# A third split block in three of four chunks, and x in one buffer instead of two

## The diff under test

Chunks 0, 1 and 2 of each pair get a third split block (block 9 of 0 to 11); its low part is made on DVE, in a new `third_low`, after the transpose of unit 2k + 5. ACT's `probs_high` and `values_high` widen by that block. `x_sb` becomes a single buffer: x of pair p is loaded after the store of pair p - 1, at the first chunk of pair p + 1, and no longer at the second chunk of pair p.

```diff
+    SPLITS = (3, 3, 3, 2)
+    SPLIT = max(SPLITS)
     PLAIN = BLOCKS - SPLIT
+    PAIRED = BLOCKS - 2
...
-        values_hi = sb("values_hi", [P, CHUNKS, SPLIT, P], F32R)
+        values_hi = sb("values_hi", [P, sum(SPLITS), P], F32R)
...
-        x_sb = sb("x_sb", [P, 2, 2, P], F32)
+        x_sb = sb("x_sb", [P, 2, P], F32)
...
             def load_x(p):
-                if p >= 2:
-                    sp.wait_ge(out_stored[p % 2], 16 * (p // 2))
-                sp.dma_start(x_sb[:, p % 2, :, :], rows_of(x, p)).then_inc(x_landed[p % 2], 16)
+                if p:
+                    sp.wait_ge(out_stored, 16 * p)
+                sp.dma_start(x_sb[:, :, :], rows_of(x, p)).then_inc(x_landed, 16)
...
             for k in range(ALL_CHUNKS):
                 p, c = divmod(k, CHUNKS)
                 move(k)
                 if 0 <= k - 1 and k - 1 + SLOTS < ALL_CHUNKS:
                     load_adj(k - 1 + SLOTS)
                 if c == 0 and p >= 2:
                     store(p - 2)
                 if c == 0 and p + 2 < PAIRS:
                     load_xt(p + 2)
-                if c == 1 and p >= 2:
-                    load_x(p)
+                if c == 0 and p >= 2:
+                    load_x(p - 1)
...
-                    if b < PLAIN:
+                    if b < plain(k):
                         ...
-                    if b == PLAIN:
+                    if b == plain(k) and k < CHUNKS:
+                        pe.wait_ge(values_ready, k + 1)
+                    if b == PAIRED:
                         pe.wait_ge(probs_ready, k + 1)
-                        if k < CHUNKS:
-                            pe.wait_ge(values_ready, k + 1)
+                    elif b < PAIRED:
+                        pe.wait_ge(third_probs_ready, thirds(k) + 1)
...
+            def third_low(k):
+                dve.wait_ge(probs_hi_ready, k + 1)
+                nc.vector.tensor_tensor(split_columns(cols_lo, k, PLAIN, PAIRED),
+                                        split_columns(cols_of, k, PLAIN, PAIRED),
+                                        high_parts(k, PLAIN, PAIRED).bitcast(F32),
+                                        ALU.subtract).then_inc(third_probs_ready, 1)
...
                 turn_blocks(g)
+                if g % 2 and g >= 5 and SPLITS[(g // 2 - 2) % CHUNKS] > 2:
+                    third_low(g // 2 - 2)
```

More of the change, by code:

```diff
@@ L43, in gnn_attention_norm @@
     CHUNK_STEPS = BLOCKS // 2
-    SPLIT = 2
+    SPLITS = (3, 3, 3, 2)
+    SPLIT = max(SPLITS)
     PLAIN = BLOCKS - SPLIT
+    PAIRED = BLOCKS - 2
     STEPS = CHUNKS * CHUNK_STEPS
@@ L143, in gnn_attention_norm @@
         xt_landed = [sem(f"xt_landed{i}") for i in range(2)]
-        x_landed = [sem(f"x_landed{i}") for i in range(2)]
-        out_stored = [sem(f"out_stored{i}") for i in range(2)]
+        x_landed = sem("x_landed")
+        out_stored = sem("out_stored")
         consts_ready = sem("consts_ready")
@@ L168, in gnn_attention_norm @@
         probs_ready = sem("probs_ready")
+        third_probs_ready = sem("third_probs_ready")
         denom_ready = sem("denom_ready")
@@ L190, in quadrant, with split_columns, plain, values_high_parts @@
             return ring[a * Q : (a + 1) * Q, k % SLOTS, :, c * PART : (c + 1) * PART].bitcast(F32)
-        def split_columns(cols, k):
-            return cols[:, k % TURNED, :, :, PLAIN * Q :].rearrange("p t a m -> p (t a) m")
+        def split_columns(cols, k, first, end=BLOCKS):
+            return cols[:, k % TURNED, :, :, first * Q : end * Q].rearrange("p t a m -> p (t a) m")
+        def plain(k):
+            return BLOCKS - SPLITS[k % CHUNKS]
+        def values_high_parts(i):
+            return values_hi[:, sum(SPLITS[:i]) : sum(SPLITS[: i + 1]), :]
+        def high_parts(k, first, end=BLOCKS):
+            return probs_hi[:, :, (first - PLAIN) * Q : (end - PLAIN) * Q]
+        def thirds(k):
+            return k // CHUNKS * sum(n > 2 for n in SPLITS) + sum(n > 2 for n in SPLITS[: k % CHUNKS])
         def turned(k, a, c):
@@ L239, in store @@
                 sp.wait_ge(normed, p + 1)
-                sp.dma_start(rows_of(out, p), x_sb[:, p % 2, :, :]).then_inc(out_stored[p % 2], 16)
+                sp.dma_start(rows_of(out, p), x_sb[:, :, :]).then_inc(out_stored, 16)
             sp.dma_start(weight_sb, weight_t).then_inc(weight_landed, 16)
@@ L261, in _ @@
             load_x(0)
-            load_x(1)
             for k in range(ALL_CHUNKS):
@@ L271, in _ @@
                     load_xt(p + 2)
-                if c == 1 and p >= 2:
-                    load_x(p)
+                if c == 0 and p >= 2:
+                    load_x(p - 1)
             store(PAIRS - 2)
+            load_x(PAIRS - 1)
             store(PAIRS - 1)
-            for i in range(2):
-                sp.wait_ge(out_stored[i], 16 * (PAIRS // 2))
+            sp.wait_ge(out_stored, 16 * PAIRS)
         @block.tensor
@@ L332, in sum_values @@
                         continue
-                    if b == PLAIN:
+                    if b == plain(k) and k < CHUNKS:
+                        pe.wait_ge(values_ready, k + 1)
+                    if b == PAIRED:
                         pe.wait_ge(probs_ready, k + 1)
-                        if k < CHUNKS:
-                            pe.wait_ge(values_ready, k + 1)
-                    n = b - PLAIN
-                    v_hi = values_hi[:, k % CHUNKS, n, :]
+                    elif b < PAIRED:
+                        pe.wait_ge(third_probs_ready, thirds(k) + 1)
+                    v_hi = values_high_parts(k % CHUNKS)[:, b - plain(k), :]
                     v_lo = values_lo[:, k % CHUNKS, b, :]
-                    p_hi = probs_hi[:, :, n * Q : (n + 1) * Q]
-                    p_lo = split_columns(cols_lo, k)[:, :, n * Q : (n + 1) * Q]
+                    p_hi = high_parts(k, b, b + 1)
+                    p_lo = split_columns(cols_lo, k, b, b + 1)
                     pe.matmul(to, v_hi, p_hi, start=first, stop=False)
@@ L408, in values_high @@
                 act.wait_ge(values_landed[i], 16 * 4)
-                nc.scalar.activation(values_hi[:, i, :, :], values_sb[:, i, PLAIN:, :],
+                nc.scalar.activation(values_high_parts(i), values_sb[:, i, plain(i) :, :],
                                      ACT.Copy).then_inc(values_hi_ready, 1)
@@ L420, in probs_high @@
                     act.wait_ge(steps_summed, CHUNK_STEPS * k)
-                nc.scalar.activation(probs_hi[:, :, :], split_columns(cols_of, k), ACT.Copy).then_inc(probs_hi_ready, 1)
+                nc.scalar.activation(high_parts(k, plain(k)), split_columns(cols_of, k, plain(k)),
+                                     ACT.Copy).then_inc(probs_hi_ready, 1)
             for h in range(3):
@@ L483, in values_low @@
                 dve.wait_ge(values_hi_ready, i + 1)
-                nc.vector.tensor_tensor(values_lo[:, i, PLAIN:, :], values_sb[:, i, PLAIN:, :],
-                                        values_hi[:, i, :, :].bitcast(F32), ALU.subtract).then_inc(values_ready, 1)
+                nc.vector.tensor_tensor(values_lo[:, i, plain(i) :, :], values_sb[:, i, plain(i) :, :],
+                                        values_high_parts(i).bitcast(F32), ALU.subtract).then_inc(values_ready, 1)
+            def third_low(k):
[4 more added lines that the diff above has]
+                                        ALU.subtract).then_inc(third_probs_ready, 1)
             def copy_sum(p):
@@ L504, in add_rows @@
                 dve.wait_ge(inv_denom_ready, p + 1)
-                dve.wait_ge(x_landed[i], 16 * (p // 2 + 1))
+                dve.wait_ge(x_landed, 16 * (p + 1))
                 for t in range(2):
                     last = nc.vector.scalar_tensor_tensor(
-                        x_sb[:, i, t, :], sum_ps[i][:, 1, t * P : (t + 1) * P], inv_denom[:, i, t : t + 1],
-                        x_sb[:, i, t, :], ALU.mult, ALU.add)
+                        x_sb[:, t, :], sum_ps[i][:, 1, t * P : (t + 1) * P], inv_denom[:, i, t : t + 1],
+                        x_sb[:, t, :], ALU.mult, ALU.add)
                 last.then_inc(y_ready, 1)
@@ L515, in statistics @@
                 for t in range(2):
-                    last = nc.vector.bn_stats(stats[:, i, t, :], x_sb[:, i, t, :])
+                    last = nc.vector.bn_stats(stats[:, i, t, :], x_sb[:, t, :])
                 last.then_inc(stats_ready, 1)
@@ L526, in norm @@
                 for t in range(2):
-                    last = nc.vector.tensor_scalar(x_sb[:, i, t, :], x_sb[:, i, t, :],
+                    last = nc.vector.tensor_scalar(x_sb[:, t, :], x_sb[:, t, :],
                                                    mean_var[:, i, t, 0:1], inv_std[:, i, t : t + 1],
@@ L559, in _ @@
                     norm(p)
+            third_low(ALL_CHUNKS - 2)
             norm(PAIRS - 2)
@@ L604, in probs_low @@
                 pool.wait_ge(probs_hi_ready, k + 1)
-                nc.gpsimd.tensor_tensor(split_columns(cols_lo, k), split_columns(cols_of, k),
```

(3 more changed lines are left out.)

## What the kernel has to compute

```python
anchor_adj = jnp.einsum('md,de,ne->mn', x, weight, input)       # 6144 x 6144
scores = jnp.where(adj > 0, anchor_adj, -2 ** 32 + 1)
atten = jax.nn.softmax(scores / 0.07, axis=1)
x = layernorm(x + atten @ input, axis=-1)
```

## Where the time went without the edit

| | |
|---|---|
| median of 3 runs | 940.85 us (939.61 to 941.04) |
| the profiled execution: time / span | 941.25 / 939.4 us |
| granted TensorE clock, mean share of full | 0.988 |
| PE, PEld busy | 97%, 82% |
| ACT, DVE, POOL busy | 85%, 80%, 78% |
| chain that ended last | PE 89%, POOL 3%, DVE 3%, DMA 2%, ACT 1% |
| ACT waiting for DVE's exp_bias | 85.4 us, 24 times |
| ACT mask (L388) waiting for DMA of adj | 8.8 us, 10 times |
| DVE (L457) waiting for PE's scores | 25.1 us, 27 times |

### Its profile

How to read it: one execution, slowest core, us unless ns; L and a number is a source line. 1 busy time by engine, 2 the same in 40 slices (tenths; PEclk the granted TensorE clock), 3 DMA queues, 4 the chain that set the end, 5 groups by cost and what they waited for, 6 DMA issues and landing times.

```text
span 939.4 us, 13384 instructions
## 1 busy us (share of the span) xinstructions
PE 912.0 (97%) x4296; PEld 771.2 (82%) x4296; DVE 753.6 (80%) x918; ACT 802.6 (85%) x884; POOL 731.7 (78%) x880
## 2 busy tenths in 40 slices
PE   7879999999999999999999999999999999999986
PEld 3668888888888888888888888888888888888875
DVE  3797888878878888888788788887887887888883
ACT  3688898898988988989989889889898898898891
POOL 0477878877878788778778787887887787977884
PEclk9989999999999999999999999999999999999998
DMA  8977888888789779878887797797887977978741
GB/s 337 338 189 224 285 240 257 267 248 276 239 257 272 244 229 290 251 244 272 250 276 239 244 274 256 230 287 225 271 266 245 286 233 240 275 238 245 226 111 39
DMA packets 99190, 232.88 MB, mean 248 GB/s; under 512 B 15088, under 2 KB 73008, under 8 KB 99120
## 3 DMA queue, kind: packets, MB, share of 16 engines
q1 hardware_dynamic: 98096, 228.88, 78.6%
q0 software_dynamic: 1024, 3.15, 1.4%
HBM read 163.64 MB, written 3.15 MB: 178 GB/s over the span
## 4 chain that ended last, share of the span: by engine, by line
PE 89%; POOL 3%; DVE 3%; DMA 2%; issue 1%; ACT 1%; SPq 1%; POOLq 0%; DVEq 0%; ACTq 0%
PE sum_ps L331 40%; PE score_ps L308 13%; PE score_ps L306 13%; PE score_ps L307 13%; PE sum_ps L342 2%; PE sum_ps L343 2%; PE sum_ps L344 2%; POOL cols_of L599 2%; DMA ring<-inputs_t_dram 1%; PE sum_ps L288 1%; DVE ring L457 1%; DVE ring L472 1%; POOL cols_of_r L605 1%; ACT ring L395 1%; PE sum_ps L350 1%
## 5 line engine op out<-in xcount | busy, mean ns | idle before, releaser
L599 POOL COPY cols_of<-ring 32x768 f32<-32x768 f32 x664 | 549.7, 828 | 51.3 <-DVE ring L472 12.3
L331 PE MATMUL sum_ps<-cols_of,values 128*128 128x256 f32 x1920 | 490.5, 380 | 0.0
L331 PEld LDWEIGHTS sum_ps<-cols_of,values 128*128 128x128 f32 x1920 | 363.4, 190 | 66.4
L472 DVE STREAM_TRANSPOSE ring<-ring 128x1536 f32<-128x1536 f32 x192 | 339.7, 1770 | 85.8 <-ACT ring L395 85.6
L395 ACT ACTIVATE ring<-ring,exp_bias 128x1536 f32<-128x1536 f32 x192 | 301.9, 1573 | 87.8 <-DVE exp_bias L467 85.4
L457 DVE CUSTOM_DVE_ANT_0 ring<-score_ps,ring 128x1536 f32<-128x1536 f32 x192 | 333.2, 1735 | 39.8 <-PE score_ps L308 25.1
L306 PE MATMUL score_ps<-keys_hi,query_hi 128*128 128x512 f32 x576 | 313.6, 544 | 8.2 <-DVE unit_max L457 8.2
L388 ACT ACTIVATE ring<-ring 128x1536 f32<-128x1536 int32 x192 | 282.6, 1473 | 9.0 <-DMA ring<-adj_dram 8.8
L308 PE MATMUL score_ps<-keys_hi,query_lo_r 128*128 128x512 f32 x576 | 228.4, 396 | 0.0
L307 PE MATMUL score_ps<-keys_lo,query_hi 128*128 128x512 f32 x576 | 227.4, 395 | 0.0
L605 POOL TENSOR_TENSOR cols_of_r<-cols_of,probs_hi 128x512 fp32r<-128x512 f32 x96 | 123.8, 1289 | 114.5 <-ACT probs_hi L421 112.5
(11 more groups left out here) (34 smaller groups left out, 286.8 us busy)
## 6 DMA issues: line engine op xcount, KB each, us to landing
ring<-adj_dram SPq DMA_DIRECT2D x178, 768.0 KB, 5.9
cols_of<-ring SPq DMA_DIRECT2D x663, 96.0 KB, 2.9
ring<-adj_dram SPq DMA_DIRECT2D x7, 1536.0 KB, 18.8
query_lo<-x_t_dram SPq DMA_DIRECT2D x24, 128.0 KB, 6.6
values<-values_dram POOLq DMA_DIRECT2D x16, 192.0 KB, 14.6
x_sb<-x_dram SPq DMA_DIRECT2D x24, 128.0 KB, 6.6
out_dram<-x_sb SPq DMA_DIRECT2D x24, 128.0 KB, 6.4
ring<-inputs_t_dram SPq DMA_DIRECT2D x3, 768.0 KB, 15.6
```

Source lines behind the costliest of these rows:

```text
L331: last = pe.matmul(to, values_sb[:, k % CHUNKS, b, :], probs, start=first, stop=end)
L472: nc.vector.transpose(unit(g), unit(g)).then_inc(blocks_turned, 1)
L599: last = nc.gpsimd.tensor_copy(turned(k, a, c), quadrant(k, a, c))
```

## Forecast, written ahead of the run

The prediction took PE to bound the kernel before, and SP's delay to make PE wait after the change. It summed 941 + 63 - 5 to about 999 us, between 960 and 1012 us.

## Measured

Slower: a run takes 7.6% more time than it did.

The changed kernel takes 1011.26 us (median of 4 runs, 1010.27 to 1013.77); the kernel before, on the same chip, 940.54 us. The ratio is 1.0762, with a 95% interval of 1.0747 to 1.0777: about 71 us slower. The profiled execution took 1013.77 us, its span 1012.0 us.

A forecast was written before the change was run, and what follows sets the result against it.

The forecast's parts named there:

- the hold: SP, waiting at x's load for the store's landing, starts the next chunk's moves 4.3 us later; 63 us over 21 pairs.
- the slack: Spare time of 1.07 us before DVE's last maximum of the pair, leaving about 3 us of the delay per pair.
- the third blocks' term: On PE, a third split block takes 0.07 us off in each of 72 chunks, 5 us in all.
- The rival of the prediction: Store and adj land early, slack takes up SP's delay, PE stays the bound: 936 us; chance of over 0.2% faster 0.07.

## Review

### Why the prediction was right about the hold and wrong about the third blocks

**Main cause: right.** The prediction said that the load of x, standing in SP's stream right behind the store whose landing it awaits, would hold every later move and adj load, and that the delay would recur in each pair. The runs bear this out: SP's wait for the store's landing, with the moves and the adj load standing behind it, is the main cause of the 71 us (1011.26 against 940.54 us). With the change to x alone the kernel took 1000.07 us against 938.84 us, 61 us of the 71; with only a wait for the store's landing added to the kernel before, 988.04 us; and with the store issued ahead of the moves, so that it has landed when SP comes to the wait, the change to x cost nothing (940.29 us against 940.05 us). The Trainium skill says the same of the mechanism: "DMA engines do not wait on semaphores", any wait is done by the sequencer that issues (DMA: Bandwidth & Descriptors, Anatomy of one DMA). That section describes DMAs issued by gpsimd, and these are issued by SP; the trace agrees all the same, 105.7 us of waiting in SP's queue, and in the pair read no move issued between the store at 456.13 us and 462.77 us.

**Its size: nearly right, in part by rounding.** The prediction put the hold at 4.3 us and the slack at 1.07 us, called the rest about 3 us and took it 21 times, 63 us; unrounded it would have been 68 us. Measured are 61 us, and 39.94 us a pair with the change to x alone against 36.98 us before, 2.96 us more. In that kernel the load of adj is issued 11.18 us after the store against 7.21 us before (medians of nineteen pairs), 4.0 us later, and less the slack that is 2.9 us. The store took 6.0 us to land (6.5 us assumed). ACT waited for adj 74.9 us in 25 waits in the changed kernel, 3.0 us each.

**The step that failed: the third blocks' term, in sign.** The prediction took 5 us off for 72 plain blocks fewer on PE, 0.07 us each, and wrote 941 + 63 - 5 = 999 us. It had itself said just before that PE would wait and that its 5 us were then worth almost nothing, and that DVE's extra operation adds "a little"; neither went into the sum. Measured, the third blocks add 11 us to the kernel with the held queue (1011.26 against 1000.07 us), and 13 to 14 us where the queue isn't held (ratio 1.0154 against 1.0003). With 61 and 11 us in place of 63 and -5 the sum is 1013 us. The term was off by 16 us, more than the 12 us by which the changed kernel took longer than forecast. The range went up to 1012 us, 1.0756 of the 940.85 us it was reckoned from; the measured ratio of 1.0762 is just over that, though the median of 1011.26 us is not.

**Why they cost.** The saving on PE is there, 0.43 us for a plain block against 0.36 us for a split one. What it costs elsewhere was read in kernels with the early store, where SP isn't held.

With third blocks in chunks 0 and 1 only, the kernel took 945.04 us against 938.84 us, though it had 48 plain blocks fewer. DVE had 1.07 us of slack ahead of the pair's last maximum. A low part on DVE takes 0.38 us by itself and mostly 0.70 to 0.79 us where POOL makes its own low part at the time, and two of them stand ahead of that maximum. In that kernel its wait for PE was gone, and PE's weight load waited 23 times for POOL's low part (5 times before). This is read from the traces; no run takes the low parts off DVE. How it adds up to 6 us is open as well: the two profiled executions differ by only 3.1 us (944.36 and 941.25 us), and 2.5 us of the longer one are lost before the sixth pair's first exponential (229.29 against 226.80 us), where nothing was tested. In the regular pairs it is 0.10 us each (37.08 against 36.98 us).

The third one, in chunk 2, added another 8 us (953.11 us). It comes where PE has no slack: its low part stood behind a transpose of 1.78 us, and PE waited for it, 0.49 us a pair over sixteen pairs. In all sixteen the chain that ended last goes through that low part. PE's work and this wait together make an estimated 37.26 us a pair (36.98 - 0.21 + 0.49); measured 37.46 us. Placed ahead of the transpose the low part made the kernel slower still, 964.95 us against 940.05 us: the transpose came 1.09 us later, the moves and the load of adj behind it by as much, and ACT waited 18.3 us for adj instead of 3.6 us.

In the changed kernel itself, with the queue held, the third blocks add 0.36 us a pair (40.30 against 39.94 us): there one low part, 0.72 us, stands between the transpose and the pair's last maximum. Which part of the 11 us comes from that and which from PE's waits no run separates.

**The rival of the prediction**, short landings that the slack takes up, 936 us, didn't happen. The store's landing had a median of 6.0 us and adj's 6.1 us, against 6.4 and 5.9 us before. In the pair read adj came 4.6 us after its issue, 0.7 us less than assumed, but the moves ahead of it took 5.70 us to issue instead of 4.44 us.

### What to carry to other kernels

In a queue that is issued in order, a wait for a DMA's landing holds every DMA behind it, so ask of such a wait what stands behind it and how much slack that has. To wait safely, put the awaited transfer earlier in the stream, ahead of other work, rather than the waiter right behind it; here this one move of an issue was worth 58 us. When work goes from the bounding engine to a less busy one, compare it with that engine's slack at the place where it lands, not with its share of idle time (DVE was 80% busy and had 1.07 us of slack where it counted), and look where in the chain the bounding engine waits for the result (in chunk 2 at once, 0.49 us a pair).

### What the runs showed of the hardware that I had not expected

**DVE's low part ends 0.28 us after POOL's.** The same DVE operation (128 x 256, fp32r from two SBUF inputs) takes 0.38 us alone, and mostly 0.70 to 0.79 us when it starts while POOL makes its own low part. From the changed kernel, alone and beside it (POOL's stood from 478.96 to 480.26 us):

```profile
469.62 0.38 DVE L507 TENSOR_TENSOR cols_of_r<-cols_of,probs_hi 128x256 fp32r<-128x256 f32 x1
...
479.82 0.72 DVE L507 TENSOR_TENSOR cols_of_r<-cols_of,probs_hi 128x256 fp32r<-128x256 f32 x1
```
```profile
478.96 1.30 POOL L633 TENSOR_TENSOR cols_of_r<-cols_of,probs_hi 128x512 fp32r<-128x512 f32 x1 [3.07 <-ACT probs_hi L438]
```

The Trainium skill lists GpSimd's SBUF interfaces as shared with VectorE, with contention where a DVE instruction has two SBUF inputs (GPSIMD Engine Reference, Specifications); the trace agrees, 0.72 us against 0.38 us. In the changed kernel 44 of DVE's 72 low parts overlap one of POOL's in time; all 44 take 0.69 to 0.73 us and end 0.27 to 0.29 us after POOL's. The other 28 have a median of 0.38 us. In the kernel with third blocks in chunks 0 and 1 and the early store, those that start sooner after POOL's take up to 1.25 us, and they too end 0.27 to 0.29 us after it. Where DVE starts first, in the kernel with the low part ahead of the transpose, it takes 0.42 or 0.43 us, and POOL takes 1.45 to 1.47 us instead of 1.28 us. This looks as if the one that comes second waits for the first; no run parts the two engines.

**TensorE's clock fell after a long wait.** In the changed kernel PE stood 2.25 us before a third block that it began at 451.19 us; then, by window (us, busy time of PE, PEld, DVE, ACT, POOL with instruction counts, granted clock, DMA share, GB/s):

```profile
440.00:452.00 12.00, 9.75 (x48) 8.15 (x47) 9.35 (x12) 9.70 (x10) 8.33 (x11) 0.98 0.77 238
452.00:455.00 3.00, 3.00 (x12) 2.61 (x11) 2.50 (x3) 2.96 (x5) 2.87 (x4) 0.53 0.63 151
455.00:481.00 26.00, 26.00 (x126) 22.00 (x126) 20.48 (x27) 20.94 (x23) 19.25 (x24) 1.00 0.81 234
```

For about 3 us PE ran near its lower level, 1.2 GHz, and then at 2.4 GHz again. Over 300 to 900 us the granted clock was 0.98 here and 1.00 with the change to x alone. The lower clock may be a part of the third blocks' 11 us in the held kernel; no run separates it.

**A small transfer landed sooner with less queued ahead of it.** The 128 KB load of x landed in 2.2 us once SP had stood still and in 6.6 us before. The 128 KB store took 6.0 us behind two loads of adj, and 2.9 us where it was issued ahead of the chunk's moves and loads (medians). No run varies only what is queued ahead.
